# Local attention heads in pairs, with their 64-row score matmuls side by side, and part of the softmax division on GpSimd

## The chip, the cores and the metric

The kernel runs on the eight NeuronCores of one Trainium2 chip. Each core computes 256 of 2048 tokens (two tiles of 128) from start to end, and the cores exchange nothing. The metric is the device time of the slowest core in microseconds.

## The reference

One transformer layer with modulated layer norms. `x` is 2048 x 512, everything is float32.

```
mod = (silu(c) @ wmod), six rows: sa, ca, ga, sb, cb, gb     # ga, gb kept away from 0
h = layernorm(x) * (1 + ca) + sa
q, k, v = h Wq^T, h Wk^T, h Wv^T       # 32 heads of 64; rotary position on q and k
heads 0..29: blocks of 256 queries see the 128 keys before the block and the block, causal
heads 30, 31: all earlier tokens
a = softmax(q k^T / 8) v;   x = x + ga * (a Wo^T + bo)
h = layernorm(x) * (1 + cb) + sb
x = x + gb * (keep2of4(silu(h w_gate) * (h w_up)) w_down)     # 2 of 4 neighbours kept by magnitude
```

## The kernel before

Precision comes from splitting: each float32 operand of a matmul is written as a high part (float32r) and a low part (what is left), and a product is three matmuls, high by high, high by low, low by high. ScalarE writes high parts (`w.high`, L125; `side`, L558), GpSimd the low parts of weights (`w.low`, L137) and of the attention's outputs (L469), VectorE the other low parts.

The attention has three parts: norms with the first projections, the two global heads (L786 to L1067), and the 30 local heads, which are changed. A local head `i` has two query tiles (`qt` 0 and 1) of 128; tile 0 sees 256 keys and tile 1 sees 384. Two neighbouring heads are a pair: their queries and keys lie turned in `q_hi`, `q_lo`, `k_hi`, `k_lo`, one head in partitions 0 to 63, the other in 64 to 127. The loop of the heads is written out for each engine by hand, with semaphores between them:

- TensorE turns the weights of head `i-1` (`turn_weights`, L846, five 128x128 transposes into `ps_p`), computes the scores of head `i` (`head_scores`, L834, three matmuls of 256 and three of 384 columns into the banks `ps_s[0]` and `ps_s[1]`), then side work, then the values of head `i-1` (`values`, L862).
- VectorE adds the mask, finds the row's extreme and writes `prob` from PSUM (`head_max`, L1099), joins the output of head `i-2` (`output`, L1125), writes the low parts of the turned weights (`weights_low`, L1104), and in `divide` (L1113, L1116) the inverses of the sums, and `prob` of the second query tile times its inverse.
- ScalarE copies one half of the output (`output_half`, L623), writes the weights' high parts (`weights_high`, L609), the exponentials with their sums (`exponents`, L638), and divides the first query tile (`divide`, L615).
- GpSimd has the additions that end the rotation of queries and keys (L458), and the low parts of L469 and L137.

The side work of a head is listed in `HEAD_SIDE`: `("Q"|"K"|"V", octet, tile)` projects one tile for the next eight heads (L690, 12 matmuls of 512 columns), `("O", octet, tile)` is a piece of the output projection (L762), `TK` and `TQ` turn keys and queries of the pair that comes next (L740), `AG` turns the global heads' output and `MR` a gate. Three PSUM banks (`side`) go round among them. `HEAD_SPLITS` says after which head half a weight is split into high and low part, `SPLIT_OUTPUT` and `LAST_SPLIT` when outputs are. `HEAD_MODS` puts 16 products of the modulation (L934) between heads on VectorE, `FINISH_MODS` their ends (L944 to L954), `LOAD_MODS` their loads. After the last head come the last pieces of the output projection, the residual sum (L1140, L1180), the second norm and the feed-forward part, which the change doesn't touch.

## Time and profile before

| | |
|---|---|
| Time, median of 3 runs | 408.47 us (408.37 to 409.85) |
| Span of the profiled execution, slowest core | 407.3 us (the cores: 404.1 to 407.3; its own time isn't listed apart from the three) |
| TensorE busy | 351.7 us, 86% |
| VectorE busy | 313.1 us, 77% |
| ScalarE busy | 241.7 us, 59% |
| GpSimd busy | 157.4 us, 39% |
| Mean granted TensorE clock of the cores | 0.965 to 0.973 of full |
| Local heads, first to last score matmul | 138.4 to 300.2 us |
| Feed-forward part | from 320.0 us |

The span goes from the first to the last instruction of a core; the time of a run is taken around the whole program, and the median is 1.2 us above this span. A row of the profile names an engine, a line of the kernel, output and inputs, how many instructions it stands for, their busy time, and the idle time before them with what ended it. A matmul's duration is longer than the distance to the next start, as matmuls are pipelined: for TensorE distances between starts count.

### The profile page before, as it was taken

What the parts mean: (1) busy time and instruction counts of PE and PEld (TensorE: products, weight loads), DVE (VectorE), ACT (ScalarE), POOL (GpSimd) and SP (SyncE); (2) the same over time, 40 slices, a digit from 0 to 9 for tenths busy, and PEclk for the clock granted to TensorE, in tenths of its full rate; (3) what the DMA queues carried; (4) which work ended last, traced back from release to release, by engine and by line L of the source; (5) the groups of instructions that cost most, each with busy time, mean ns of one, the idle gap of its engine ahead of it and who ended that gap; (6) DMA issues with size and microseconds to landing.
All of it is one profiled execution on the core that took longest, in us unless ns stands there. A gap on an engine that the chain in (4) does not pass through costs nothing. (4 is left out here: it accounts for less than half of the span.)

```text
span 407.0 us, 6056 instructions; the slowest of 8 cores (404.1 to 407.3 us)
## 1 busy us (share of the span) xinstructions
PE 351.7 (86%) x1935; PEld 290.8 (71%) x1935; DVE 313.1 (77%) x765; ACT 241.7 (59%) x494; POOL 157.4 (39%) x90
## 2 busy tenths in 40 slices
PE   0358869699899999999999999999984697999896
PEld 0357757578688888788888888788863576778684
DVE  1975566744666788998999799978797779698974
ACT  3556565631778667777777868769774435254410
POOL 0073353511044414642574245746727215053300
PEclk9998999999999999999999999999999599699999
DMA  8997370200002490260234023322322770502001
GB/s 187 291 283 292 113 197 2 103 2 0 1 2 103 112 302 3 102 183 3 78 105 172 12 94 114 121 89 103 105 103 104 277 241 0 206 2 103 0 2 52
DMA packets 12127, 44.36 MB, mean 109 GB/s; under 512 B 1088, under 2 KB 4160, under 8 KB 8640
## 3 DMA queue, kind: packets, MB, share of 16 engines
q1 hardware_dynamic: 10944, 39.78, 29.7%
q10 hardware_dynamic: 1152, 4.19, 3.6%
q8 instruction: 16, 0.26, 0.3%
q14 instruction: 15, 0.12, 0.1%
HBM read 43.45 MB, written 0.52 MB: 108 GB/s over the span
## 5 line engine op out<-in xcount | busy, mean ns | idle before, releaser
L137 POOL TENSOR_TENSOR w_lo<-w_raw,w_hi 128x1024 fp32r<-128x1024 f32 (+1 forms) x39 | 92.2, 2374 | 84.6 <-ACT w_hi L125 84.6
L690 PE MATMUL side<-w_hi,hT_hi 128*128 128x512 f32 (+3 forms) x152 | 42.7, 406 | 7.8 <-DVE hT_lo L1002 6.6
L638 ACT ACTIVATE prob<-prob,negmax 128x256 f32<-128x256 f32 (+1 forms) x60 | 33.5, 561 | 16.7 <-DVE negmax L1099 15.9
L125 ACT ACTIVATE w_hi<-w_raw 128x1024 fp32r<-128x1024 f32 (+1 forms) x40 | 39.9, 1010 | 5.1 <-DMA w_raw<-wq 4.0
L690 PE MATMUL side<-w_lo,hT_hi 128*128 128x512 f32 (+3 forms) x152 | 39.2, 383 | 0.0
L1099 DVE CUSTOM_DVE_ANT_0 prob<-ps_s,mask_sb 128x256 f32<-128x256 f32 (+1 forms) x60 | 28.5, 487 | 13.7 <-PE ps_s L834 12.0
L690 PE MATMUL side<-w_hi,hT_lo 128*128 128x512 f32 (+3 forms) x152 | 37.7, 371 | 0.0
L458 POOL TENSOR_TENSOR k_tok<-rope_parts 128x512 f32<-128x512 f32 (+1 forms) x12 | 14.5, 1211 | 55.4 <-DVE rope_parts L924 55.4
L690 PEld LDWEIGHTS side<-w_hi,hT_hi 128*128 128x128 f32 x152 | 26.6, 204 | 12.1 <-DVE hT_lo L1002 7.0
L708 PE MATMUL side<-ident,xg 128*128 128x128 f32 x64 | 12.7, 325 | 23.8 <-ACT xg L503 15.3
L690 PEld LDWEIGHTS side<-w_lo,hT_hi 128*128 128x128 f32 x152 | 29.1, 203 | 4.9
L690 PEld LDWEIGHTS side<-w_hi,hT_lo 128*128 128x128 f32 x152 | 27.9, 195 | 4.6
L708 PEld LDWEIGHTS side<-ident,xg 128*128 128x128 f32 x64 | 8.6, 161 | 27.1 <-issue 13.7
L1104 DVE TENSOR_TENSOR pt_lo<-ps_p,pt_hi 128x512 fp32r<-128x512 f32 (+1 forms) x60 | 26.4, 479 | 1.0 <-ACT pt_hi L609 0.6
L137 POOL TENSOR_TENSOR w_lo<-w_late_raw,w_hi 128x1024 fp32r<-128x1024 f32 x6 | 15.4, 2561 | 25.8 <-ACT w_hi L125 25.8
L615 ACT ACTIVATE prob<-prob,rden 128x256 f32<-128x256 f32 x30 | 15.3, 511 | 16.3 <-DVE rden L1113 16.3
L609 ACT ACTIVATE pt_hi<-ps_p 128x512 fp32r<-128x512 f32 (+1 forms) x60 | 23.0, 435 | 3.3 <-PE ps_p L846 2.4
L862 PE MATMUL ps_o<-pt_hi,v_tok 128*128 128x256 f32 (+1 forms) x90 | 22.5, 281 | 0.8 <-DVE pt_lo L1104 0.7
L846 PE MATMUL ps_p<-ident,prob 128*128 128x128 f32 x150 | 21.4, 273 | 1.9 <-ACT prob L615 1.1
L921 DVE TENSOR_TENSOR rope_parts<-side,rope_sb 128x512 f32<-128x512 f32 (+2 forms) x29 | 16.7, 577 | 7.2 <-PE side L690 7.2
L862 PE MATMUL ps_o<-pt_lo,v_tok 128*128 128x256 f32 (+1 forms) x90 | 22.0, 279 | 0.0
L834 PE MATMUL ps_s<-k_hi,q_hi 64*128 64x256 f32 (+1 forms) x60 | 21.4, 357 | 0.0
(200 smaller groups left out, 963.6 us busy)
## 6 DMA issues: line engine op xcount, KB each, us to landing
xg<-x_groups SPq DMA_DIRECT2D x16, 256.0 KB, 8.8
w_raw<-wo SPq DMA_DIRECT2D x4, 1024.0 KB, 4.8
w_raw<-wq SPq DMA_DIRECT2D x3, 1024.0 KB, 9.7
w_raw<-wk SPq DMA_DIRECT2D x3, 1024.0 KB, 9.6
w_raw<-wv SPq DMA_DIRECT2D x3, 1024.0 KB, 4.8
w_late_raw<-wd SPq DMA_DIRECT2D x3, 1024.0 KB, 7.0
w_mod<-wmod SPq DMA_DIRECT2D x4, 512.0 KB, 9.4
rope_sb<-wmod ACTq DMA_DIRECT2D x4, 512.0 KB, 3.8
```

The lines of the kernel that those rows point to most:

```text
L125: self.nc.scalar.activation(self.parts(u)[0][:, part, 0:n], raw[:, part, 0:n], ACT.Copy).then_inc(self.hi_done, 1)
L137: self.nc.gpsimd.tensor_tensor(self.parts(u)[1][:, part, 0:n], self.raw_place(u)[0][:, part, 0:n], f32(self.parts(u)[0][:, part, 0:n]), AL ...
L609: nc.scalar.activation(pt_hi[:, i % 2, cols], ps_p[k][:, 0:cols.stop - cols.start], ACT.Copy).then_inc(pt_high, 1)
L638: nc.scalar.activation(row, row, ACT.Exp, bias=negmax[:, c:c + 1], scale=-1.0, accum_out=den[:, c:c + 1]).then_inc(exped, 1)
L690: last = nc.tensor.matmul(out, left[a][:, c, left_cols], right[b][:, c, right_cols], start=(k == 0), stop=(k == 3 * n_chunks - 1))
L708: last = nc.tensor.transpose(out[:, i * P:(i + 1) * P], xg_tile(k, i)[:, c * P:(c + 1) * P], ident[:, :])
L834: last = nc.tensor.matmul(ps_s[qt][:, 0:width], a[rows, pair % 2, qt * P:(qt + 1) * P], b[rows, pair % 2, 0:width], start=(m == 0), stop=( ...
L846: last = nc.tensor.transpose(ps_p[k][:, b * P:(b + 1) * P], prob[:, i % 2, block * P:(block + 1) * P], ident[:, :])
L862: last = nc.tensor.matmul(ps_o[:, out], v_tok[o % 2][:, t, h, :], pt[:, i % 2, cols], start=(n == 0), stop=(n == 2 * LT - 1))
L921: nc.vector.tensor_tensor(t1, src, cos, ALU.mult)
L1099: nc.vector.tensor_tensor_reduce(row, src, mask[:, m0:m1], NEG_SCALE, 3e38, ALU.add, ALU.min, negmax[:, c:c + 1]).then_inc(row_max, 1)
L1104: nc.vector.tensor_tensor(pt_lo[:, i % 2, cols], ps_p[k][:, 0:cols.stop - cols.start], f32(pt_hi[:, i % 2, cols]), ALU.subtract).then_inc( ...
```

## The change

The loop runs over 15 pairs of heads, `j`, and no longer over 30 heads.

- `pair_scores(j, qt)` computes one query tile of both heads: six matmuls which alternate between the head in rows 0 to 63, whose scores go to `ps_s[0]`, and the head in rows 64 to 127 with `ps_s[1]`. Tile 0 stands ahead of the pair's first units, tile 1 behind them.
- `turn_weights` turns four blocks of one head, four of the other, and, after the first units, the fifth blocks of both. High and low parts of the turned weights are then 512, 512 and 256 columns.
- The inverses are taken for one query tile of both heads at a time (`inverses`). ScalarE divides tile 0 of both heads; tile 1 is divided by GpSimd (`divide`, two `tensor_scalar` of 384 columns a pair). On GpSimd they stand behind the weight halves and outputs of the pair before.
- The modulation's products now stand between the maxima of tile 1 and its inverses.
- `ps_o` holds both heads' values in 512 columns; one ScalarE copy of all (`output_copied`) replaces two of half the rows, and two additions per pair stay.
- Outputs are split in groups of two pairs, later of one; the units are spread evenly, two per pair (`PAIR_UNITS`), so that the last pair has units too. `TK` of pair 1 moves from the global heads into the first pair. Two weight halves are split per pair.
- After the last pair: transposes, output projection of chunks 0 and 3, transposes, chunk 1, values, chunk 2.
- The buffer that the program sets aside for descriptors of software DMAs is 4096 bytes. No DMA of this kernel is issued on GpSimd.

```diff
-                def head_scores(i):
-                    _, _, pair, p0 = head(i)
-                    rows = slice(p0, p0 + D)
-                    pe.wait_ge(side_read, NUMBER["TQ", pair] + 1)
-                    for qt in range(OWN):
-                        width = (2 + qt) * P
-                        if i > 0:
-                            pe.wait_ge(row_max, 2 * (i - 1) + qt + 1)
-                        for m, (a, b) in enumerate(((q_hi, k_hi), (q_hi, k_lo), (q_lo, k_hi))):
-                            last = nc.tensor.matmul(ps_s[qt][:, 0:width], a[rows, pair % 2, qt * P:(qt + 1) * P], b[rows, pair % 2, 0:width],
+                def pair_scores(j, qt):
...
+                    if j > 0 or qt == 1:
+                        pe.wait_ge(row_max, 4 * j + 2 * qt)
+                    for m, (a, b) in enumerate(((q_hi, k_hi), (q_hi, k_lo), (q_lo, k_hi))):
+                        for hd in range(2):
+                            rows = slice(hd * D, hd * D + D)
+                            last = nc.tensor.matmul(ps_s[hd][:, 0:width], a[rows, j % 2, qt * P:(qt + 1) * P], b[rows, j % 2, 0:width],
                                                     start=(m == 0), stop=(m == 2))
...
+                def divide(j, hd):
+
+                    pool.wait_ge(rden_done, 2 * j + 2)
+                    row = prob[:, hd, block_cols(1)]
+                    nc.gpsimd.tensor_scalar(row, row, rden[:, 2 + hd:3 + hd], None, ALU.mult).then_inc(divided[1], 1)
+
+                for j in range(PAIRS + 1):
+                    if j < PAIRS:
+                        for u in first_units(j):
+                            side(u)
+                        divide(j, 0)
+                        divide(j, 1)
+                        for u in second_units(j):
+                            side(u)
+                    for pairs in outputs_of(j - 2) if j < 14 else []:
+                        outputs_low(pairs)
+                    for name, h, _ in PAIR_SPLITS[j]:
                         w.low(pool, name, (h,))
...
-                    row = prob[:, i % 2, block_cols(1)]
-                    nc.vector.tensor_scalar(row, row, rden[:, c + 1:c + 2], None, ALU.mult).then_inc(divided[1], 1)
...
+                for j in range(PAIRS):
+                    pair_max(j, 0, 0)
+                    pair_max(j, 0, 1)
+                    if j > 0:
+                        weights_low(j - 1, 0)
+                        weights_low(j - 1, 1)
+                    inverses(j, 0)
+                    if j > 1:
+                        output(j - 2)
+                    for u in first_units(j):
                         side(u)
+                    pair_max(j, 1, 0)
+                    pair_max(j, 1, 1)
+                    if j > 0:
+                        weights_low(j - 1, 2)
+                    for i in (2 * j, 2 * j + 1):
+                        if i in HEAD_MODS:
+                            modulation(*HEAD_MODS[i])
+                        if i in FINISH_MODS:
+                            finish_modulation(FINISH_MODS[i])
+                    inverses(j, 1)
+                    for u in second_units(j):
                         side(u)
...
+                for j in range(PAIRS):
+                    if j > 0:
+                        turn_weights(j - 1, 0)
+                        turn_weights(j - 1, 1)
+                    pair_scores(j, 0)
+                    for u in first_units(j):
                         side(u)
+                    if j > 0:
+                        turn_weights(j - 1, 2)
+                    pair_scores(j, 1)
+                    for u in second_units(j):
+                        side(u)
+                    if j > 0:
+                        values(j - 1)
+                turn_weights(PAIRS - 1, 0)
+                turn_weights(PAIRS - 1, 1)
+                last_output(0)
+                turn_weights(PAIRS - 1, 2)
+                last_output(1)
+                values(PAIRS - 1)
                 last_output(2)
```

TensorE, a head in the middle of the loop before (`prob` are the weights of the head before, `side` a bank of side work, `k_tok` keys to be turned):

```order
L846 MATMUL ps_p0<-ident,prob 128x128 [waits pt_low,divided1,divided0]
L846 MATMUL ps_p0<-ident,prob 128x128 x3
L846 MATMUL ps_p1<-ident,prob 128x128 [waits pt_low]
L834 MATMUL ps_s0<-k_hi,q_hi 128x256 [waits row_max,side_read]
L834 MATMUL ps_s0<-k_lo,q_hi 128x256
L834 MATMUL ps_s0<-k_hi,q_lo 128x256
L834 MATMUL ps_s1<-k_hi,q_hi 128x384 [waits row_max]
L834 MATMUL ps_s1<-k_lo,q_hi 128x384
L834 MATMUL ps_s1<-k_hi,q_lo 128x384
L740 MATMUL side1<-ident,k_tok1 128x128 [waits rope_done,side_read]
```

The same place after, the first tile of a pair:

```order
L873 MATMUL ps_p0<-ident,prob 128x128 [waits pt_low,divided1,divided0]
L873 MATMUL ps_p0<-ident,prob 128x128 x3
L873 MATMUL ps_p1<-ident,prob 128x128 [waits pt_low,divided1,divided0]
L873 MATMUL ps_p1<-ident,prob 128x128 x3
L858 MATMUL ps_s0<-k_hi,q_hi 128x256 [waits row_max,side_read]
L858 MATMUL ps_s1<-k_hi,q_hi 128x256
L858 MATMUL ps_s0<-k_lo,q_hi 128x256
L858 MATMUL ps_s1<-k_lo,q_hi 128x256
L858 MATMUL ps_s0<-k_hi,q_lo 128x256
L858 MATMUL ps_s1<-k_hi,q_lo 128x256
L764 MATMUL side0<-ident,k_tok1 128x128 [waits rope_done,side_read]
```

The six matmuls of tile 0 belong to two heads and alternate between their banks; those of tile 1 stand behind the first unit.

GpSimd, before, from the first rotation of octet 2 on (`k_tok`, `q_tok` are rotated keys and queries, `w_lo` low parts of weights):

```order
L458 TENSOR_TENSOR k_tok<-rope_parts 128x512 [waits side_read,side_done]
L137 TENSOR_TENSOR w_lo<-w_raw,w_hi 128x1024 [waits w_hi_done]
L458 TENSOR_TENSOR k_tok<-rope_parts 128x512 [waits side_read,side_done]
L469 TENSOR_TENSOR aT_lo<-aT,aT_hi 128x512 [waits a_high]
L458 TENSOR_TENSOR k_tok<-rope_parts 128x512 [waits side_read,side_done]
L469 TENSOR_TENSOR aT_lo<-aT,aT_hi 128x512 [waits a_high]
```

After, the same stretch:

```order
L492 TENSOR_SCALAR prob<-prob,rden 128x384 [waits rden_done] x2
L475 TENSOR_TENSOR aT_lo<-aT,aT_hi 128x512 [waits a_high]
L137 TENSOR_TENSOR w_lo<-w_raw,w_hi 128x1024 [waits w_hi_done] x2
L463 TENSOR_TENSOR k_tok<-rope_parts 128x512 [waits side_read,side_done]
L492 TENSOR_SCALAR prob<-prob,rden 128x384 [waits rden_done] x2
L463 TENSOR_TENSOR k_tok<-rope_parts 128x512 [waits side_read,side_done] x2
L492 TENSOR_SCALAR prob<-prob,rden 128x384 [waits rden_done] x2
L463 TENSOR_TENSOR q_tok<-rope_parts 128x512 [waits side_read,side_done]
L475 TENSOR_TENSOR aT_lo<-aT,aT_hi 128x512 [waits a_high]
L137 TENSOR_TENSOR w_lo<-w_raw,w_hi 128x2x384 [waits w_hi_done] x2
```

The divisions (L492) stand behind what the pair before left on GpSimd, up to an output's low part and two weight halves.

VectorE after, a pair with two products of the modulation (L967), from the second tile's maxima (L1132) to its inverses (L1145):

```order
L1132 ISA prob,negmax<-ps_s0,mask_sb 128x384 [waits scores,pt_turned]
L1132 ISA negmax 128x1
L1132 ISA prob,negmax<-ps_s1,mask_sb 128x384 [waits scores,pt_turned]
L1132 ISA negmax 128x1
L1137 TENSOR_TENSOR pt_lo<-ps_p0,pt_hi 128x256 [waits pt_high]
L967 ISA rope_sb,modc<-rope_sb,silu_c 128x512 [waits mod_loaded0]
L967 ISA modc 128x1
L967 ISA rope_sb,modc<-rope_sb,silu_c 128x512 [waits mod_loaded0]
L967 ISA modc 128x1
L1145 RECIPROCAL rden<-den 128x2 [waits divided1,exped]
```

Before, the products stood behind a head's division; now the inverses, and so GpSimd's divisions, wait for them.

## Rows read from the trace of the kernel before

**Rows 1.** Windows: length, busy us of PE, PEld, DVE, ACT, POOL, then PEclk

```profile
200.00:240.00 40.00, 39.95 (x236) 34.06 (x235) 36.39 (x102) 29.65 (x75) 19.91 (x12) 1.00 0.29 88
...
280.00:320.00 40.00, 29.90 (x166) 23.91 (x164) 31.82 (x81) 25.42 (x56) 21.08 (x10) 0.94 0.28 99
```

**Rows 2.** Who waited for whom, 145 to 290: us in total, times, longest

```profile
DVE prob L1099 <- PE ps_s L834: 11.1, 13, 1.8
...
PE ps_o L862 <- DVE pt_lo L1104: 0.3, 1, 0.3
```

**Rows 3.** Score line L834: duration ns min/median/max, first and last start us

```profile
L834 PE MATMUL ps_s<-k_hi,q_hi x60: 330/360/386, 138.4 to 299.9; 64*128 64x256 f32 x30, 64*128 64x384 f32 x30
```

**Rows 4.** TensorE in order of time, one local head: start, duration, operation

```profile
210.18 0.38 PE L834 MATMUL ps_s<-k_hi,q_hi 64*128 64x256 f32 x1
210.40 0.28 PE L834 MATMUL ps_s<-k_lo,q_hi 64*128 64x256 f32 x1
210.52 0.28 PE L834 MATMUL ps_s<-k_hi,q_lo 64*128 64x256 f32 x1
...
210.82 0.33 PE L834 MATMUL ps_s<-k_lo,q_hi 64*128 64x384 f32 x1
210.99 0.34 PE L834 MATMUL ps_s<-k_hi,q_lo 64*128 64x384 f32 x1
211.26 0.55 PE L740 MATMUL side<-ident,k_tok 128*128 128x128 f32 x3
211.56 1.17 PE L690 MATMUL side<-w_hi,hT_hi 128*128 128x512 f32 x4
...
214.44 0.28 PE L862 MATMUL ps_o<-pt_hi,v_tok 128*128 128x256 f32 x1
...
215.13 0.38 PE L846 MATMUL ps_p<-ident,prob 128*128 128x128 f32 x2
```

**Rows 5.** TensorE in order of time, values of the global heads

```profile
127.78 0.28 PE L799 MATMUL side<-vg,ptg_hi 128*128 128x128 f32 x1
127.89 0.28 PE L799 MATMUL side<-vg,ptg_lo 128*128 128x128 f32 x1
```

**Rows 6.** Instruction groups by shape, 145 to 290: busy us, mean ns of one

```profile
L137 POOL TENSOR_TENSOR w_lo<-w_raw,w_hi 128x1024 fp32r<-128x1024 f32 x14 | 35.6, 2549 | 14.6 <-ACT w_hi L125 14.6
...
L1104 DVE TENSOR_TENSOR pt_lo<-ps_p,pt_hi 128x512 fp32r<-128x512 f32 x27 | 18.4, 681 | 0.3
...
L638 ACT ACTIVATE prob<-prob,negmax 128x384 f32<-128x384 f32 x26 | 15.9, 613 | 0.5
...
L1099 DVE CUSTOM_DVE_ANT_0 prob<-ps_s,mask_sb 128x384 f32<-128x384 f32 x27 | 15.0, 554 | 1.5
...
L1125 DVE TENSOR_TENSOR aT<-ps_o,half 64x256 f32<-64x256 f32 x26 | 10.9, 419 | 0.4
...
L921 DVE TENSOR_TENSOR rope_parts<-side,rope_sb 128x512 f32<-128x512 f32 x10 | 6.8, 681 | 0.0
...
L458 POOL TENSOR_TENSOR k_tok<-rope_parts 128x384 f32<-128x384 f32 x3 | 3.0, 1013 | 12.6 <-DVE rope_parts L924 12.6
```

**Rows 7.** Lines L1116, L934, L469: duration ns min/median/max

```profile
L1116 DVE TENSOR_SCALAR prob<-prob,rden x30: 420/420/2594, 141.1 to 302.8; 128x384 f32<-128x384 f32 x30
L934 DVE CUSTOM_DVE_ANT_0 rope_sb<-rope_sb,silu_c x8: 674/688/1934, 143.6 to 264.1; 128x512 f32<-128x512 f32 x8
L469 POOL TENSOR_TENSOR aT_lo<-aT,aT_hi x6: 1285/1296/1755, 199.6 to 288.4; 128x512 fp32r<-128x512 f32 x6
```

**Rows 8.** All engines in order of time, behind the last head

```profile
303.40 0.76 PE L846 MATMUL ps_p<-ident,prob 128*128 128x128 f32 x5 [1.08 <-ACT prob L615]
...
310.29 0.48 PE L762 MATMUL side<-w_hi,aT_hi 128*128 128x512 f32 x1 [1.93 <-DVE aT_lo L1130]
...
310.71 5.13 POOL L137 TENSOR_TENSOR w_lo<-w_raw,w_hi 128x1024 fp32r<-128x1024 f32 x2 [1.34 <-ACT w_hi L125]
...
311.99 1.65 DVE L1180 TENSOR_TENSOR x<-x,yacc 128x512 f32<-128x512 f32 x1
```

More of the change, by code:

```diff
@@ L253 @@
 LOADED_LATE = SHARED[RAW_RING:]
-def turned_first(units):
-    first = [u for u in units if u[0] in ("TK", "TQ")]
-    return first, units[len(first):]
 def octet_heads(o):
@@ L693, in three_passes, with side @@
                     return last
-                def side(u, pairs=(0, 1, 2, 3)):
+                def side(u, chunks=(0, 1, 2, 3)):
                     kind, n, out = u[0], NUMBER[u], bank(u)
@@ new lines, in turn_weights @@
+                def turn_weights(j, k):
+                    if k < 2:
+                        pe.wait_ge(divided[0], 2 * j + k + 1)
+                        pe.wait_ge(divided[1], 2 * j + k + 1)
+                    if k == 2:
+                        pe.wait_ge(pt_low, 3 * j + 1)
+                    elif j > 0:
+                        pe.wait_ge(pt_low, 3 * j - k)
+                    for b, (hd, block) in enumerate([(0, 4), (1, 4)] if k == 2 else [(k, 0), (k, 2), (k, 1), (k, 3)]):
+                        last = nc.tensor.transpose(turned_bank(k)[0][:, b * P:(b + 1) * P], prob[:, hd, block * P:(block + 1) * P], ident[:, :])
@@ new lines, in inverses, with output @@
+                def inverses(j, qt):
+                    c = slice(2 * qt, 2 * qt + 2)
+                    dve.wait_ge(exped, 4 * j + c.stop)
+                    if j > 0:
+                        dve.wait_ge(divided[qt], 2 * j)
+                    nc.vector.reciprocal(rden[:, c], den[:, c]).then_inc(rden_done, 1)
+                def output(pair):
+                    if pair >= 4:
+                        dve.wait_ge(a_low, [g.start <= pair - 4 < g.stop for g in SPLIT_OUTPUT].index(True) + 1)
+                    dve.wait_ge(a_copied, pair + 1)
+                    for hd in range(2):
+                        rows, others = slice(hd * D, hd * D + D), slice(D - hd * D, 2 * D - hd * D)
+                        nc.vector.tensor_tensor(aT[rows, pair % 4, :], ps_o[rows, hd * OWN * P:(hd + 1) * OWN * P], both[others, hd, :], ALU.add).then_inc(a_done, 1)
```

355 lines of the change are left out of this document (151 added, 204 removed), and 3 rows, old and new, of the table PAIR_UNITS.

## Prediction

> **What bounds the kernel now.** I read the stretches first. In the head loop TensorE is busy 39.95 of 40 us, VectorE 36.39, ScalarE 29.65, GpSimd 19.91, and TensorE's clock is the full one; in the last stretch of the attention TensorE falls to 29.90 of 40 [rows 1]. The waits then say who waits for whom: in the loop VectorE waits 11.1 us for score matmuls, and TensorE next to nothing, 0.3 us for the weights' low parts [rows 2]. So the loop is a queue of TensorE instructions, and a microsecond off that queue is a microsecond off the end, as long as the others keep up; VectorE has 9% left.
>
> A local head in the queue [rows 4]: scores from 210.18, transposes of the next keys from 211.26, a projection unit of 12 matmuls from 211.56, six value matmuls from 214.44, and the next head's five transposes from 215.13. The first head's first score matmul starts at 138.4, the last head's 384-column one, 0.46 behind its first, at 299.9 [rows 3]: (299.9 - 0.46 - 138.4)/29 = 5.55 us a head, so 11.1 us for what I call the pair. The scores take 1.08 us of a head: 256-column matmuls start 0.12 us apart, 384-column ones 0.17, and the first start (0.22) and the exit to 128-row work (0.27) cost 0.10 more each. The heads of a pair use the lower and the upper 64 rows.
>
> **The change part by part.**
> *Side by side scores.* The same 12 matmuls a pair, in two blocks of six that alternate between the halves and between two PSUM banks. No row of this trace alternates. Bounds: at best two run wholly together, and a pair costs three starts of 0.12, three of 0.17 and four edges of 0.10, 1.27 us for 2.16: 0.89 saved a pair, 13.3 us in 15. At worst nothing runs together: 0. Between them stands the nearest row: 128-column matmuls, each with a weight load of its own, start 0.11 us apart [rows 5], not a quarter of the 0.235 that 512 columns take (0.94 us for four of the unit [rows 4]). So a matmul with its own load has a floor of 0.11 us, be it the load or the issue. Six a block at 0.11 with two edges make 0.86, two blocks 1.72, for 2.16: 0.44 a pair, **6.6 us** in 15. I take this value, as every run of short matmuls here keeps to it on average (six value matmuls in 0.69).
>
> The Trainium skill, TensorEngine Tiling (Array Packing), Key Properties, has a rule for the other side: different tiles can load weights and multiply in parallel. By it the floor is shared too, and the first bound, 13.3 us, holds. The 0.11 was measured inside one row group, so this trace can't refute the rule.
>
> *Transposes, values, projections.* Ten transposes a pair as before (8 and 2 for 5 and 5) with as many edges, 12 value matmuls, the same units. 0, since the order of units hardly changes.
> *VectorE* loses 30 divisions, 0.42 us each when alone and up to 2.59 [rows 7]. Worth nothing by itself, as VectorE isn't the bound, but it leaves VectorE at most 0.91 x 11.1 - 0.84 = 9.3 us of work in a pair of 10.7.
> *ScalarE* has one 512-column copy for two of 256: its 0.74 x 11.1 = 8.2 us stays about 8. 0, below 10.7.
> *The division on GpSimd* puts a slower engine in the chain from scores to transposes. No row has its form. From below VectorE's 0.42 bounds it [rows 7]; from above the 384-column two-input addition takes 1.01 [rows 6], and GpSimd's low parts of the outputs go from 1.29 to 1.76 when crowded [rows 7], a factor 1.37, so 1.38. I take 1.0, same engine and width, 2.0 for a pair.
>
> The Trainium skill, GPSIMD Engine Reference, Engine selection, says that one-input work there goes at about line rate. From its 1.2 GHz I estimate 0.32 us for 384 columns and some 0.5 with a start-up; the stalls in the loop (1.5 us below) would then go, and the sum would be -4.9 for -3.4.
>
> *Does the chain fit?* Time in the stage of a pair: TensorE has eight transposes to 1.0, first scores to 1.9, keys and unit to 5.1, two transposes to 5.4, second scores to 6.2, queries and unit to 9.3, values to 10.7. Before the second maxima VectorE has two maxima of 256 (0.7), two low parts (1.2), inverses (0.2), two outputs (0.7), low keys (0.5), all from about 1.9, and the rotation of the first unit (1.3, from 5.2): the maxima start at 6.5 and not at 6.3, and end at 7.5 [rows 6], their starts some 0.08 closer than the durations. The second exponential of 0.61 ends at 8.3, I allow 0.2 for the read of its sum and 0.15 for the inverses: GpSimd divides from 8.7 to 9.7 and 10.7. The next transposes need the first head at 10.7 (slack 1.0), those of the second head 0.5 later, at 11.2 (slack 0.4). It fits, barely. Modulation products now stand between maxima and inverses, 0.68 us each alone and up to 1.93 [rows 7]. One hides behind the exponentials; two in a stage (four stages) push the inverses back 0.6, 0.2 beyond the slack. GpSimd too must fit: between two pairs of divisions it has 8.7 us for up to two rotations of 1.28, an output part of 1.29 and two weight halves of 2.55 [rows 6, 7]: 8.9 at worst, in some five stages of 15. For all of it I charge **1.5 us**.
> *First pair.* No values lie behind its second scores: cover 3.1 us. Its chain with two products is 1.0 + 1.25 + 0.3 + 2.0 = 4.6, of which the second head may come 0.5 late: **+1.0**.
> *Last pair and exit.* Before, TensorE waits 1.08 us at 303.40 and 1.93 at 310.29, and VectorE's addition at 311.99 takes 1.65 for 0.68, while GpSimd works from 310.71 [rows 8]. Now the last wait has a full copy and two outputs for one each (+0.6), and four weight halves stand back to back on GpSimd where VectorE has sums and low parts with two SBUF inputs, held as that addition was; I charge two holds of 1.1, somewhat under half of 2.55. The old 1.08 goes, since output projection stands there, and the 311.99 hold (1.0): **+0.7**.
>
> Sum: -6.6 + 1.5 + 1.0 + 0.7 = -3.4. The profiled span is 407.3 us on its slowest core, 1.2 below the median of 408.47 that is the time; what lies around it doesn't change. 407.3 - 3.4 = 403.9 for the span, and 408.47 - 3.4 = **405.1** for the time. A measurement here tells some 0.5%, 2.0 us.
>
> **The rivals.**
> *Full overlap.* -13.3. TensorE comes 0.45 us sooner to each division and the slack is gone, so stalls rise: about 4 in the loop, 1.3 at the first pair, 0.9 at the end. -7.1: 401.4, and 398 if the division takes 0.5. For it: disjoint rows and banks. Against it: the floor of 0.11.
> *Slower: the division comes late.* GpSimd works in order, and the division stands behind weight halves. The second division ends at 8.7 + 2d; against 11.2 it decides from d = 1.25, and stalls of 2(d - 1.25) a pair eat the gain of 3.4 at d = 1.36. At 1.38 that is 3.9 us, and with the same crowding in the weight halves (2.9 for 2.55, twice a stage, in ten stages) another 6, less the 1.5 charged: about 413. For it: the crowded rows. Against it: most GpSimd rows are near their minimum.
> *No overlap at all.* 11.1 a pair as before, slack larger by 0.4, so only the ends count, 0.6 and 0.7: 409.8.
> *VectorE the bound*: 9.3 of 10.7 speaks against it.
>
> **How the numbers follow.** Forecast 0.38, full overlap 0.27, late division 0.20, none 0.13, rest 0.02. Faster by over 0.5%: full overlap and most of the forecast's case, 0.60; within 0.5%: the rest of it and most of no overlap, 0.20; slower: 0.20. The range, 398 to 411, takes in full overlap with a quick division and the late division where it costs up to 6.
>
> **What would show it.** Score matmuls start 0.11 apart at 256 and at 384 columns (0.06 and 0.085 by full overlap, 0.12 and 0.17 by none). A division near 1.0 us. TensorE waits for divided weights hardly at all outside the first pair. A stage of 10.7 us. Wrong if the stage is over 11.1, or if transposes wait for the division everywhere.

## The result and the profile after

The changed kernel takes 413.99 us, the median of four runs (411.9, 413.22, 414.75 and 428.52), for 408.57 before on the same chip. Ratios here and below leave disturbed runs out, such as the last of these; medians count all. The ratio is 1.0104, with a 95% interval of 1.0068 to 1.014: slower by about 1%. The forecast was 405.1, the range 398 to 411, so the time is outside the range and on the other side. The profiled execution took 411.9 us, its slowest core spans 409.7 (before 407.3).

The stretches, with the columns of [rows 1]:

```profile
200.00:240.00 40.00, 37.06 (x233) 30.05 (x232) 27.96 (x86) 28.21 (x68) 30.11 (x21) 1.00 0.32 99
240.00:280.00 40.00, 36.92 (x240) 31.13 (x238) 29.58 (x93) 31.42 (x76) 28.11 (x19) 1.00 0.32 106
280.00:320.00 40.00, 31.21 (x174) 25.05 (x175) 29.64 (x66) 22.42 (x48) 25.93 (x14) 0.91 0.29 106
```

In the loop no engine is full any more: TensorE fell from 39.95 to 37.06 of 40, VectorE from 36.39 to 27.96, GpSimd rose from 19.91 to 30.11. A loop in which nobody is busy all the time is set by a chain. TensorE in order of time, one pair:

```profile
204.64 0.63 PE L873 MATMUL ps_p<-ident,prob 128*128 128x128 f32 x4 [0.29 <-issue]
205.86 0.63 PE L873 MATMUL ps_p<-ident,prob 128*128 128x128 f32 x4 [0.59 <-issue]
206.42 0.39 PE L858 MATMUL ps_s<-k_hi,q_hi 64*128 64x256 f32 x2
206.64 0.28 PE L858 MATMUL ps_s<-k_lo,q_hi 64*128 64x256 f32 x2
206.76 0.28 PE L858 MATMUL ps_s<-k_hi,q_lo 64*128 64x256 f32 x2
206.97 0.55 PE L764 MATMUL side<-ident,k_tok 128*128 128x128 f32 x3
...
210.47 0.44 PE L858 MATMUL ps_s<-k_hi,q_hi 64*128 64x384 f32 x2
210.75 0.34 PE L858 MATMUL ps_s<-k_lo,q_hi 64*128 64x384 f32 x2
210.93 0.34 PE L858 MATMUL ps_s<-k_hi,q_lo 64*128 64x384 f32 x2
211.19 0.44 PE L764 MATMUL side<-ident,q_tok 128*128 128x128 f32 x2
...
216.72 0.63 PE L873 MATMUL ps_p<-ident,prob 128*128 128x128 f32 x4 [0.46 <-issue]
```

Two things are to be seen. The two heads' score matmuls run wholly together: both of a kind are given with one start (x2), and a block takes 0.55 us (206.42 to 206.97) or 0.72 us (210.47 to 211.19), as long as one head's three take alone (E5). That is 1.27 a pair for the 2.16 of before. And TensorE waits ahead of the transposes: those of the second head start 1.22 us behind those of the first, which is the length of one division. VectorE and GpSimd in the same pair, in order of time:

```profile
210.64 0.68 DVE L954 TENSOR_TENSOR rope_parts<-side,rope_sb 128x512 f32<-128x512 f32 x1
...
211.90 0.55 DVE L1132 CUSTOM_DVE_ANT_0 prob<-ps_s,mask_sb 128x384 f32<-128x384 f32 x1
...
213.89 0.17 DVE L1145 RECIPROCAL rden<-den 128x2 f32<-128x2 f32 x1 [0.62 <-issue]
```

```profile
214.16 2.46 POOL L492 TENSOR_SCALAR prob<-prob,rden 128x384 f32<-128x384 f32 x2 [0.73 <-DVE rden L1145]
```

The chain of one stage: transposes of the second head 205.86, second scores 210.47 (4.61), first maximum 211.90 (1.43, as the rotation's products stand ahead of it until then), reciprocals 213.89 (1.99), two divisions from 214.16 to 216.62 (2.73), next transposes of the second head 216.72 (0.10): 10.86 us. The first score matmul of line L858 starts at 138.5 and the last of 384 columns at 295.3; with 4.05 us between the two blocks of a pair (206.42 to 210.47) the 14 steps take (295.3 - 138.5 - 4.05)/14 = 10.91 us each. I call this number the stage below; before, the pair took 11.1. The loop is about 1.5 us shorter on four of the other cores, which makes 10.8 there.

The division, duration min/median/max of 30:

```profile
L492 POOL TENSOR_SCALAR prob<-prob,rden x30: 1240/1244/1248, 146.5 to 299.7; 128x384 f32<-128x384 f32 x30
```

The end, VectorE, GpSimd and TensorE in order of time, one fence each:

```profile
306.75 2.77 DVE L1170 TENSOR_TENSOR x<-x,yacc 128x512 f32<-128x512 f32 x1
309.44 2.82 DVE L1165 TENSOR_TENSOR yacc<-yacc,gates 128x512 f32<-128x512 f32 x1
312.29 0.88 DVE L1154 TENSOR_TENSOR aT<-ps_o,both 64x256 f32<-64x256 f32 x2
```

```profile
306.42 5.30 POOL L137 TENSOR_TENSOR w_lo<-w_raw,w_hi 128x1024 fp32r<-128x1024 f32 x2 [0.59 <-ACT w_hi L125]
```

```profile
306.25 0.47 PE L785 MATMUL side<-w_hi,aT_hi 128*128 128x512 f32 x1 [1.59 <-DVE aT_lo L1160]
...
314.23 0.77 PE L785 MATMUL side<-w_hi,aT_hi 128*128 128x512 f32 x1 [4.94 <-DVE aT_lo L1160]
314.79 0.63 PE L785 MATMUL side<-w_lo,aT_hi 128*128 128x512 f32 x1
315.21 0.63 PE L785 MATMUL side<-w_hi,aT_lo 128*128 128x512 f32 x1
...
319.88 1.09 PE L771 MATMUL side<-ident,yacc 128*128 128x128 f32 x4 [1.90 <-DVE yacc L1223]
...
323.61 1.62 PE L1388 MATMUL ps_g<-hT_hi,v_tok 128*128 128x512 f32 x3 [2.64 <-PEq L400]
```

While GpSimd makes two low halves of a weight, a VectorE sum and a product, each of two SBUF inputs, take 2.77 and 2.82 us for 0.68. They stand ahead of the last pair's outputs, ScalarE's copy of which is done at 309.9; the outputs start at 312.29, and TensorE waits 4.94 us. Before, the end of TensorE's queue was:

```profile
316.26 1.09 PE L747 MATMUL side<-ident,yacc 128*128 128x128 f32 x4 [3.90 <-DVE yacc L1191]
319.99 2.05 PE L1356 MATMUL ps_g<-hT_hi,v_tok 128*128 128x512 f32 x4 [2.64 <-PEq L395]
```

In the changed kernel the matmuls behind the long wait start 0.43 apart for 0.235, the lower of the clock's two levels (1.2 and 2.4 GHz), after an idle stretch of nearly 5 us.

**Where the time went.** The last 384-column scores start 4.6 us sooner (295.3 for 299.9), but with 36 matmuls of output projection, 24 of values and twelve transposes still to come where before there were 24, 12 and five: about 5.0 us of TensorE work had only moved behind that point. The loop gained nothing. From there to the feed-forward part it is 28.3 us for 20.1: 5.0 of moved work, 1.5 more of waits (1.59 + 4.94 + 1.90 for 1.08 + 1.93 + 3.90 before, two of them in [rows 8]) and a rest of 1.7, which I put down to the lower clock: six matmuls at 0.43 for 0.235 are 1.2 of it, and four transposes of 1.05 us for 0.60 most of what is left. The feed-forward part is 1.2 shorter by its span. Together 2.4, the difference of the profiled spans (+0.4 up to the scores, +5.0 - 5.0 moved, +1.5, +1.7, -1.2); the ratio makes it some 4, as this execution is the fastest of the change's.

So the questions: is the overlap of scores worth what its starts say, who takes it away, and what does the end cost?

### The profile page after: what moved, and what is told of

It reads as the page before. It is cut to its first block and busy times, and to the rows that moved or that the text cites. A ratio compares the mean times of both kernels' runs of the same rounds, so it can differ in the third digit from the quotient of the medians.

```text
span 409.7 us, 5959 instructions; the slowest of 8 cores (403.4 to 409.7 us)
## 1 busy us (share of the span) xinstructions
PE 345.2 (84%) x1935; PEld 281.3 (69%) x1935; DVE 289.6 (71%) x720; ACT 232.7 (57%) x464; POOL 190.8 (47%) x120
## 5 line engine op out<-in xcount | busy, mean ns | idle before, releaser
L137 POOL TENSOR_TENSOR w_lo<-w_raw,w_hi 128x1024 fp32r<-128x1024 f32 (+1 forms) x39 | 89.6, 2317 | 68.0 <-ACT w_hi L125 67.8
L1132 DVE CUSTOM_DVE_ANT_0 prob<-ps_s,mask_sb 128x256 f32<-128x256 f32 (+1 forms) x60 | 26.9, 486 | 35.1 <-PE ps_s L858 35.0
L492 POOL TENSOR_SCALAR prob<-prob,rden 128x384 f32<-128x384 f32 x30 | 37.0, 1244 | 28.3 <-DVE rden L1145 28.3
L125 ACT ACTIVATE w_hi<-w_raw 128x1024 fp32r<-128x1024 f32 (+1 forms) x40 | 38.7, 1009 | 2.4 <-DMA w_raw<-wq 2.4
L732 PE MATMUL side<-ident,xg 128*128 128x128 f32 x64 | 14.6, 363 | 23.1 <-ACT xg L520 15.1
L873 PE MATMUL ps_p<-ident,prob 128*128 128x128 f32 x150 | 24.5, 280 | 10.5 <-issue 8.1
L873 PEld LDWEIGHTS ps_p<-ident,prob 128*128 128x128 f32 x150 | 17.3, 142 | 16.5 <-issue 14.5
L732 PEld LDWEIGHTS side<-ident,xg 128*128 128x128 f32 x64 | 9.8, 181 | 26.6 <-issue 13.5
```

The costliest lines, as they stand in the source:

```text
L125: self.nc.scalar.activation(self.parts(u)[0][:, part, 0:n], raw[:, part, 0:n], ACT.Copy).then_inc(self.hi_done, 1)
L137: self.nc.gpsimd.tensor_tensor(self.parts(u)[1][:, part, 0:n], self.raw_place(u)[0][:, part, 0:n], f32(self.parts(u)[0][:, part, 0:n]), AL ...
L492: nc.gpsimd.tensor_scalar(row, row, rden[:, 2 + hd:3 + hd], None, ALU.mult).then_inc(divided[1], 1)
L732: last = nc.tensor.transpose(out[:, i * P:(i + 1) * P], xg_tile(k, i)[:, c * P:(c + 1) * P], ident[:, :])
L873: last = nc.tensor.transpose(turned_bank(k)[0][:, b * P:(b + 1) * P], prob[:, hd, block * P:(block + 1) * P], ident[:, :])
L1132: nc.vector.tensor_tensor_reduce(row, src, mask[:, m0:m1], NEG_SCALE, 3e38, ALU.add, ALU.min, negmax[:, c:c + 1]).then_inc(row_max, 1)
```

## The experiments

All ratios are to the kernel before, measured on the same chip in the same job; the changed kernel's own is 1.0104. Where the text says "changed kernel with ...", only the diff shown differs.

**E1, last outputs ahead of the residual sums.**

```diff
+                output(PAIRS - 1)
+                last_outputs_low(outputs_of(PAIRS - 1)[0])
                 gated(0)
                 residual(0)
                 gated(1)
-                output(PAIRS - 1)
-                last_outputs_low(outputs_of(PAIRS - 1)[0])
                 residual(1)
```

> The changed kernel, with one piece of VectorE's order at the end changed: the addition of pair 14's outputs and their low part now stand ahead of the two gate products and the first residual sum. Theory (VectorE's products, held to 2.8 us each beside GpSimd's weight halves, keep the last outputs back): output 14 starts at once when ScalarE's copy is done (309.9 in the changed kernel, where it started at 312.3), TensorE's wait of 4.9 us before the last output projection falls to about 3, and the time falls by 1 to 2.5 us, to 410 to 413 beside 411.9 to 414.8; part is given back, as the products then stand behind. Rival (the wait is made by ScalarE's copy and the split into high and low alone, and the end is long because the clock is lower): the wait stays above 4.5 and the time within 0.5 us.

411.59 us, ratio 1.0053 (1.003 to 1.0076). The wait of 4.94 became 2.67 and the next 1.90 became 3.69, as the products and the sum now stand behind. By the trace the theory holds. The 2 us in the time are at the edge of the noise, as the interval meets that of the change (1.0068 to 1.014).

**E2, both divisions on VectorE.** `divide(j, 0)` and `divide(j, 1)` move from GpSimd to VectorE, behind `inverses(j, 1)`.

> The changed kernel with the division of the second query tile's weights on VectorE again (two of about 0.42 us a pair behind the reciprocal), scores side by side as in the change. Theory (the two divisions of 1.24 us on GpSimd end the chain from scores to transposes and so set the stage of 10.9 to 11.1 us): the chain is 1.6 us shorter, the stage falls to TensorE's own queue, 10.2 to 10.4, the last pair's first score matmul starts at 286 to 289 for 295.3, and the time is 404 to 407. Rival (VectorE's load, or the modulation products ahead of the reciprocals, set the stage): the stage stays above 10.8 and the time within 2 us of the changed kernel's; the divisions on VectorE are longer than 1 us beside GpSimd's halves.

399.09 us, ratio 0.9767 (0.9697 to 0.9836): about 14 us below the change by the ratios, and 11 below the kernel before by the medians. A stretch and the score line:

```profile
200.00:240.00 40.00, 39.42 (x257) 33.33 (x256) 34.11 (x107) 30.21 (x77) 20.86 (x15) 1.00 0.36 123
```

```profile
L856 PE MATMUL ps_s<-k_hi,q_hi x60: 381/411/441, 138.3 to 281.4; 64*128 64x256 f32 x30, 64*128 64x384 f32 x30
```

TensorE is full again and the stage is (281.4 - 138.3 - 4.05)/14 = 9.93 us. That is below the 10.2 to 10.4 expected, which left out the 5.0 us of work moved behind the loop, 0.3 a stage. The two divisions take 0.87 us together.

**E3, one head's three score matmuls, then the other's.**

```diff
-                    for m, (a, b) in enumerate(((q_hi, k_hi), (q_hi, k_lo), (q_lo, k_hi))):
-                        for hd in range(2):
+                    for hd in range(2):
+                        for m, (a, b) in enumerate(((q_hi, k_hi), (q_hi, k_lo), (q_lo, k_hi))):
```

> The changed kernel, but the six score matmuls of a block are issued three for one head, then three for the other, no longer side by side. Theory (side by side they overlap wholly, and they stand in the chain that sets the stage as well as in TensorE's queue): starts are 0.11 to 0.17 us apart again, a pair's scores take 2.1 us for 1.27, the stage goes from 11.0 to 11.5 to 11.9, and the time rises by 7 to 12 us, to 420 to 425. Rival (the prediction's floor of 0.11 us a matmul, so that only half overlaps): the two blocks take 1.7 us side by side, and the time rises by 4 to 6. Rival (something outside TensorE sets the stage and the scores are covered): the time stays within 2 us.

412.81 us, ratio 1.0063 (1.0033 to 1.0093), by the time alone the last rival. The trace says otherwise, and the theory's premise fell too: the starts are in pairs as before, though the program issues the heads in turn.

```profile
212.33 0.45 PE L858 MATMUL ps_s<-k_hi,q_hi 64*128 64x384 f32 x2
212.61 0.34 PE L858 MATMUL ps_s<-k_lo,q_hi 64*128 64x384 f32 x2
212.79 0.34 PE L858 MATMUL ps_s<-k_hi,q_lo 64*128 64x384 f32 x2
213.06 0.44 PE L764 MATMUL side<-ident,q_tok 128*128 128x128 f32 x2
```

So this run did not take the overlap away and priced nothing. E5 and E12 follow up.

**E4, half a division.** The changed kernel with `row = row[:, 0:192]` ahead of GpSimd's product; the other 192 columns stay undivided.

> The changed kernel, but GpSimd divides only the first 192 of the 384 columns of each row of the second query tile (the rest is left undivided, so work is left out). Theory (the length of the two divisions sets the stage): each takes about 0.65 us for 1.24, the chain is 1.2 us shorter, the stage falls to 10.2 to 10.4, TensorE's turn waits go, and the time falls by 7 to 10 us, to 402 to 406. Rival (GpSimd works in order, and its weight halves of 2.4 us hold the divisions back, or what comes before the reciprocals does): a gain of at most 1.2 us times the stages where it comes late, 1 to 4 us.

400.74 us, ratio 0.9782 (0.9751 to 0.9812), stage 10.14. A division takes 763 ns: GpSimd still does all its divisions in the same places, and only their length went from 2 x 1.24 to 2 x 0.76. That gives back 0.8 us a stage, all but 0.2 of what E2 gives. The rival by order of queue is out, and the changed kernel's own trace says so too. This line of its view of the division tells until when GpSimd sat idle before it, for how long in total and how often:

```profile
  DVE rden L1145: 28.3, 15
```

In all 15 pairs GpSimd was idle when the reciprocals came, so nothing in its queue held a first division back.

**E5, scores apart.** E2, with the next pair's transposes between the heads:

```diff
+                    pair_scores(j, 0, 0)
+                    units = first_units(j)
+                    for u in units[:1]:
+                        side(u)
+                    pair_scores(j, 0, 1)
```

and the same around the second block.

> The kernel of the run with both divisions on VectorE, but the second head's three score matmuls of each block are issued behind the transposes of the next pair's keys (or queries), so that 128-row work stands between the heads and they can't overlap; issuing three of one head and then three of the other directly behind them left the starts in the trace as they were. Theory (two heads' score matmuls that follow each other run together and save the whole second head, 0.9 us a pair, and TensorE's queue now sets the stage): starts show one head at a time, a pair's scores take 2.2 to 2.4 us for 1.27, the stage goes from 10.0 to 11.0 to 11.2, the time rises by 13 to 17 us, to 412 to 416. Rival (the gain of 12 to 14 us of that run came from elsewhere in the rearrangement, and the overlap is worth little): it rises by less than 6.

424.71 us, ratio 1.0328 (1.0286 to 1.037), 24 us above E2 when each median is taken against the kernel before of its own job. That is more than expected, and the trace says why:

```profile
209.96 0.38 PE L855 MATMUL ps_s<-k_hi,q_hi 64*128 64x256 f32 x1
...
210.50 0.55 PE L762 MATMUL side<-ident,k_tok 128*128 128x128 f32 x3
210.98 0.38 PE L855 MATMUL ps_s<-k_hi,q_hi 64*128 64x256 f32 x1
...
211.53 1.20 PE L712 MATMUL side<-w_hi,hT_hi 128*128 128x512 f32 x4
```

One head alone takes 0.54, as long as two together (206.42 to 206.97 in the change): the second is free. Apart it costs 0.55 and 0.72, and the transposes between take 0.48 and 0.37 for 0.30 and 0.19: 1.62 a pair, and 15 pairs make 24.3. The expectation left out the edges. Against the order of before, where one head's two blocks stood together at 1.08, the overlap is worth 2.16 - 1.27 = 0.89, the prediction's upper bound.

**E6, one division each.** The first head's on VectorE, the second's on GpSimd.

> The changed kernel with the first head's second-tile division on VectorE and the second head's on GpSimd. Theory (what costs is the length of the chain, two divisions of 1.24 one behind the other on GpSimd; a single one of the second head has 0.5 us more and 1.24 less to do): it stays as fast as with both on VectorE, 398 to 401, and TensorE's waits before transposes go. Rival (a division on GpSimd costs by its engine: the handover, and the weight halves of 2.4 us that it stands behind): above 404.

400.21 us, ratio 0.9733 (0.9694 to 0.9773), stage 10.12. A division of 1.24 on GpSimd costs 0.2 us of stage for E2's 9.93, and nothing that the times tell apart, if only one stands in the chain. With E4: the length of the chain decides, not the engine.

**E7, halves of the weight later.** E2, and on GpSimd:

```diff
                     for name, h, _ in PAIR_SPLITS[j]:
+                        if j == PAIRS and name == "g1":
+                            pool.wait_ge(a_low, len(SPLIT_OUTPUT))
                         w.low(pool, name, (h,))
```

> The kernel with both divisions on VectorE, and GpSimd holds the two low halves of the weight g1 back until the last low part of the outputs is written. Theory (VectorE's two products of 2.8 us beside those halves delay output 14): the products take 0.68 us each, TensorE's wait of 4.9 before the last output projection falls to 2.2 to 2.8, and the last projection and the norm come 2 us sooner; the halves then run beside the norm and hold one sum of it to 1.5 to 2.8, so 1 to 2.5 us faster, 396.5 to 398. Rival (the products wait for something else, or the halves are needed sooner by the next stage): the wait stays above 4, or the time is not below 398.5.

395.62 us, ratio 0.9624 (0.9589 to 0.9658), the fastest kernel of the study.

```profile
292.91 0.69 DVE L1176 TENSOR_TENSOR x<-x,yacc 128x512 f32<-128x512 f32 x1
293.52 0.68 DVE L1171 TENSOR_TENSOR yacc<-yacc,gates 128x512 f32<-128x512 f32 x1
296.19 0.88 DVE L1160 TENSOR_TENSOR aT<-ps_o,both 64x256 f32<-64x256 f32 x2 [1.99 <-ACT both L639]
```

The same two instructions take 0.69 and 0.68 with GpSimd silent, and VectorE now waits for ScalarE's copy. TensorE's wait is 2.66. The feed-forward part starts 1.9 us sooner than in E2 (307.72 for 309.66).

**E8, the kernel before with GpSimd's division.** Each head's division stands on GpSimd at the head's start.

> The kernel before, one head at a time, with the division of the second query tile's weights on GpSimd alone changed. Theory (a division of 1.24 us fits where a head's transposes come 4.9 us behind its scores, and only two in a row behind the later of two split score blocks don't): 0 to 1.5 us slower or faster, 407 to 411; VectorE is freed of 0.42 us a head that nobody waits for. Rival (the division on GpSimd itself costs, as it stands behind halves, rotations and low parts there): transposes wait in many heads, and it is above 414.

489.24 us, ratio 1.1891 (1.184 to 1.1942). Far off, and first of all my placement:

```profile
216.03 1.27 POOL L458 TENSOR_TENSOR k_tok<-rope_parts 128x512 f32<-128x512 f32 x1 [5.80 <-DVE rope_parts L932]
217.25 2.33 POOL L137 TENSOR_TENSOR w_lo<-w_raw,w_hi 128x1024 fp32r<-128x1024 f32 x1
219.57 1.24 POOL L486 TENSOR_SCALAR prob<-prob,rden 128x384 f32<-128x384 f32 x1
```

In this loop VectorE makes a unit's rotation products one head later, behind the reciprocal (214.47). On GpSimd the division of that head stood behind the rotation's end and a weight half: it waited from 214.6 to 219.57, and TensorE 4.47 us with it. The granted clock of the stretch from 160 to 200 fell to 0.74.

**E9, the same with the division first.** All other work of GpSimd comes one head later.

> The kernel before with the division of the second query tile on GpSimd, as in the run of 489 us, but each head's division stands there ahead of the rotation, output part and weight half that were ahead of it (these come one head later in GpSimd's order). Theory (that run was slow because each division stood behind the rotation of the last unit, whose products VectorE makes only after this head's reciprocal, and behind a weight half; the division itself fits in a head's 5.5 us): TensorE's waits of 4 to 5.8 us go, and the time is 407 to 413. Rival (GpSimd's division costs by itself wherever it stands): above 425.

427.15 us, ratio 1.0382 (1.0338 to 1.0426). The waits of 4 to 5.8 us for divisions are gone, so most of E8's loss was place. The score line up to the 25th head, of the kernel before and of E9:

```profile
L834 PE MATMUL ps_s<-k_hi,q_hi x49: 330/381/386, 138.4 to 271.7; 64*128 64x256 f32 x25, 64*128 64x384 f32 x24
L842 PE MATMUL ps_s<-k_hi,q_hi x49: 330/381/384, 139.9 to 273.6; 64*128 64x256 f32 x25, 64*128 64x384 f32 x24
```

That is 133.3 us before and 133.7 here. With the division of 1.24 on GpSimd in every head, 24 heads cost 0.4 us more, waits of up to 0.5 us included. So the division costs the old loop next to nothing, as E8's theory said, and the rival of its price by itself is out. The loss comes later: TensorE waits 3.4 and 4.4 us for low parts of outputs, which my order also brings one head later, and its granted clock is 0.83 from 280 to 320.

**E10, the change with the halves later.** The wait of E7 in the changed kernel.

> The changed kernel, divisions on GpSimd as in the change, with the two low halves of g1 held back on GpSimd until the last low part of the outputs is written, as in the run of 395.6 us. Theory (end and loop are separate losses): the last wait falls from 4.9 to 2.7, two products from 2.8 to 0.7 us, the start of the stage behind the attention comes 2 to 3 us sooner, and the time is 409 to 411.5, about the kernel before. Rival (TensorE's clock in the end takes it back, or another wait): within 1 us of the changed kernel.

410.31 us, ratio 0.9986 (0.9969 to 1.0003). The ratio is 1.2 points, some 5 us, below the change's. In the trace the wait is 2.67, and from the last scores to the feed-forward part it is 26.2 us for 28.3. These 2.1 us are what the trace shows of the hold; where the rest of the 5 comes from isn't shown. Without the hold the change is no slower than the kernel before, and no faster.

**E11, halves behind the first sum of the norm.** E7 with the wait on that sum.

> The kernel with both divisions on VectorE and g1's low halves on GpSimd held back until the first sum ahead of the norm is done. Theory (the sum of 1.55 us was still held beside the halves, 0.69 alone, and the halves are needed only some 9 us later): 0.5 to 1 us faster than with the earlier release, 394.5 to 396. Rival (the halves come too late for the first matmuls of the next stage, or the norm's other instructions are slowed): 396 or more.

398.57 us, ratio 0.9691 (0.9653 to 0.9729): not faster than E7, and the intervals touch. The sum takes 0.69 as expected and TensorE's wait for the norm falls from 3.1 to 2.4, but in the profile this execution had two waits of 3.2 in all ahead of transposes in the loop, which E7 has not. I can't tell these apart.

**E12, E7 with the heads in turn**, the edit of E3.

> The kernel of 395.6 us (divisions on VectorE, halves later), but in each block three score matmuls of one head are issued and then three of the other. In the changed kernel that made no difference in the trace's starts; here TensorE's queue is full, so a difference would show. Theory (two heads' matmuls overlap when they stand next to each other, in either order of issue): same starts in pairs, 394.5 to 397. Rival (the equal starts were only how the trace looks, and the issue in turn costs 0.9 us a pair, hidden there by the wait for the divisions): 405 or more.

396.35 us, ratio 0.9664 (0.9621 to 0.9707), and the starts are in pairs. With TensorE full there is no room for a hidden loss of 13 us. Neighbours on different rows overlap whichever way the six are written, and 128-row work between them parts them (E5). Whether the chip or the tool that assembles the program brings them together isn't shown.

**E13, maxima first.** The changed kernel; VectorE takes the second maxima ahead of the first unit's rotation products, and GpSimd the divisions ahead of that unit's rotation.

```diff
+                    for u in first_units(j)[:-1]:
+                        side(u)
                     pair_max(j, 1, 0)
                     pair_max(j, 1, 1)
...
                     inverses(j, 1)
+                    for u in first_units(j)[-1:]:
+                        side(u)
```

> The changed kernel, divisions on GpSimd as in the change. VectorE takes a pair's second maxima ahead of the rotation products of the pair's first projection unit (these now stand behind the second reciprocals), and GpSimd makes the two divisions ahead of that unit's rotation. Nothing is taken away and no engine has less to do. Theory (the stage of 10.9 us is a chain from the second scores through maxima, exponentials, reciprocals and two divisions to the transposes; in the trace of the change the maxima start 0.7 us after their scores could be read, as rotation products stand ahead): the chain is 0.6 to 0.7 us shorter, the stage 10.2 to 10.4, the last 384-column score block starts at 286 to 289 and the time is 404 to 407. Rival (GpSimd's load or its place in the order sets the stage, not the chain): within 3 us of the changed kernel's 412 to 414.

407.08 us, ratio 0.9858 (0.9788 to 0.9928).

```profile
206.80 0.56 DVE L1132 CUSTOM_DVE_ANT_0 prob<-ps_s,mask_sb 128x384 f32<-128x384 f32 x1 [0.68 <-PE ps_s L858]
...
208.80 0.17 DVE L1145 RECIPROCAL rden<-den 128x2 f32<-128x2 f32 x1 [0.62 <-issue]
208.90 0.69 DVE L954 TENSOR_TENSOR rope_parts<-side,rope_sb 128x512 f32<-128x512 f32 x1
```

The maxima now start 0.93 us behind the scores (205.87) for 1.43, the stage is (287.6 - 138.3 - 4.05)/14 = 10.38. Nothing left GpSimd and no instruction went: 0.5 us less of chain is 0.53 us less of stage. GpSimd's order moved too, but it had been idle ahead of every first division (E4), so that alone could free nothing. This is the cleanest test of the chain.

**E14, modulation products behind the reciprocals and second units.**

> The changed kernel, with VectorE's modulation products behind the second reciprocals and the second units of a pair, and not ahead of the reciprocals. Theory (one product of 0.68 us hides behind the exponentials, two don't; four pairs have two, the first among them): 2 to 3 us faster than the changed kernel, 409 to 411.5, and TensorE's first wait of 1.6 falls to about 1. Rival (they lie in VectorE's idle time anyway): less than 1 us.

424.49 us, ratio 1.0256 (1.0179 to 1.0333). The first wait fell to 0.72, better than expected, and everything else got worse:

```profile
183.07 2.23 DVE L983 TENSOR_TENSOR gmag<-gmag,modc 128x4 f32<-128x4 f32 x1
185.34 2.30 DVE L985 SCALAR_TENSOR_TENSOR modc<-gmag 128x4 f32<-128x4 f32 x1
```

```profile
182.89 4.73 POOL L137 TENSOR_TENSOR w_lo<-w_raw,w_hi 128x1024 fp32r<-128x1024 f32 x2
```

Behind the reciprocals they meet GpSimd's weight halves: an instruction on four columns takes 2.2 us, products up to 2.86 for 0.68, the low parts of the turned weights come late, TensorE waits 2.75 and its granted clock is 0.79 to 0.81 in the stretches from 160 to 280. The low clock isn't the whole of it: the six cores at 0.953 to 0.958 still span 413.8 to 419.0. In the change the products stand ahead of the reciprocals for which GpSimd waits, and take 0.68 in the median. The theory fell; the place I called harmful was the sheltered one.

**E15, E13 and E14 and E10 together.**

> Both orders of the two kernels beside it, and g1's low halves held back as in the run of 410.3 us; the divisions are still on GpSimd. Theory (late division and held products were all that kept the change from its gain): TensorE's queue sets the stage again, 10.0 to 10.2, the loop is as with the divisions on VectorE, and the time is 396 to 400. Rival (something more goes with the divisions on GpSimd, such as the weight halves or the rotations that come later): above 402.

416.05 us, ratio 1.0061 (1.0028 to 1.0094). A miss. TensorE waits 7.1 us for low parts of the turned weights, where E14 waits 5.9.

**E16, E13 and E10**, without the modulation move.

> The kernel with VectorE's second maxima first (407 us), and g1's low halves held back as well; the modulation products stay ahead of the second reciprocals. Theory (the run of 416 us lost by its moved modulation products alone, which then ran beside GpSimd's weight halves): the two gains add, 3 us off 407, so 402 to 405.5. Rival (the gains don't add, as the loop and the end share GpSimd's queue): 407 or more.

402.59 us, ratio 0.9817 (0.9771 to 0.9862). With the divisions still on GpSimd both of the change's losses are mended in part. Its ratio is 2.9 points below the change's; the two gains apart were 2.5 and 1.2. With intervals this wide, they add or nearly do. E15 differs from this run in the place of the modulation products alone, so that place is what E15 lost by.

## Why the prediction was wrong

- **What bounds the kernel, and the score term (-6.6).** The reading of the loop as TensorE's queue holds (E2: a shorter queue, a shorter kernel). The size doesn't: "a matmul with its own load has a floor of 0.11 us" was measured inside one row group and taken for two. Measured is the upper bound, 0.89 a pair, -13.3. The rule of the Trainium skill that I set against it (TensorEngine Tiling (Array Packing), Key Properties: different tiles can load weights and multiply in parallel) holds here; two starts at 206.42 and one block of 0.55 agree with it.
- **Loop stalls (+1.5): the step that failed most.** The chain was traced through the right instructions, and its slack was called 1.0 and 0.4. With full overlap the slack shrinks by 0.45, as the prediction said in its rival. The division took 1.24 us for the 1.0 taken: "same engine and width" compared a product by a per-row scalar with an addition of two tensors. The maxima start 1.43 us behind their scores for 1.1. In the prediction's terms the chain was 10.7 less the slack of 0.4, so 10.3. It ran at 10.86: 0.46 more for the divisions, 0.33 for the maxima, 0.06 between them, and 0.29 less on TensorE. The stage came to 10.91 where TensorE's own queue gives 9.93 (E2): 0.98 by 14 is 13.7 us, the first pair's waits among them, for 2.5 charged. The stage stayed under the 11.1 that the prediction named as a sign of being wrong; its other sign came, as transposes waited in 16 places beside the first pair's two. These 13.7 us are the whole of the overlap's gain. The rival of the late division put its threshold at 1.25, by which a division of 1.24 costs nothing, because it counted with a queue of 10.7. It was taken as if it excluded full overlap; both came true together, and together they are this result. Its 413 is near the measured time, though partly for other reasons: it counted a gain of 6.6, and weight halves slowed to 2.9 us, which ran at 2.4.
- **On GpSimd's price.** The Trainium skill's GPSIMD Engine Reference, Engine selection, has one-input work there at about line rate, from which I estimated 0.5 us. The rows disagree: 1244 ns for 384 columns and 763 for 192, 2.5 ns a column, while on VectorE the same product took 0.42.
- **First pair (+1.0).** Waits of 1.60 and 0.59 ahead of its transposes, 2.2 where E2 has 0.7: the mechanism as predicted, 1.5 in size.
- **Last pair and exit (+0.7).** The mechanism was named, two holds beside the halves; each costs 2.1 and not 1.1 (E7: 0.69 and 0.68). Without them E10 has 2.1 us less between the last scores and the feed-forward part. The lower clock behind the long wait, up to 1.7 us, was in no term.
- **VectorE the bound:** it wasn't, as said.
- **The sum, by what ran.** E2's last scores start 18.5 us sooner than before (281.4 for 299.9), less 5.0 of moved work: -13.5, the overlap. The change's start 13.9 later than E2's: the stalls. Waits at the end +1.5, clock +1.7, feed-forward part -1.2: +2.4 for the -3.4 of the prediction.

## What to carry to other kernels

When a change shortens the queue of the engine that is full, work out the chain that comes next with the shorter queue, not the old one: a gain of 0.9 us a stage is worth only what the next longest loop leaves, and here it left nothing. An operation given to a slower engine in that chain is costly by its length times how many stand in a row: one of two could move at 0.2 us a stage (E6). Before putting VectorE work on SBUF inputs somewhere, look at what GpSimd does at that moment, and keep GpSimd silent in an end in which each step waits for the one before.

## What the runs showed of the hardware

- Score matmuls of two heads on rows 0 to 63 and 64 to 127 start together and cost what one costs, and do so in either order of issue as long as they are neighbours (E3, E12); with 128-row transposes between them they run apart (E5).
- A product of a float32 tile with a per-row scalar takes longer on GpSimd (1244 ns for 384 columns) than a sum of two tensors of that width (about 1010), and repeats to within 8 ns over 30 instructions.
- A VectorE instruction with two SBUF inputs beside a running GpSimd weight half is held until that half ends, whatever its size: 2.77 and 2.82 us for 512 columns, the second ending 0.54 us behind the second half (312.26 for 311.72), and 2.23 and 2.30 for four columns in E14, the second ending 0.02 behind (187.64 for 187.62). The Trainium skill's GPSIMD Engine Reference (Specifications, the row of SBUF interfaces) says that such instructions contend; the trace agrees, and makes it a full hold.
- The hold isn't limited to two SBUF inputs. The old division, one SBUF tensor times a per-row scalar, took up to 2.59 us for 0.42 beside a weight half [rows 7], and in E2 up to 1.46. VectorE instructions with an input in PSUM keep their time: the first maxima take 0.42 beside the halves as elsewhere.

```profile
260.69 2.59 DVE L1116 TENSOR_SCALAR prob<-prob,rden 128x384 f32<-128x384 f32 x1
```
